# Four pairs a group multiplied by C on ScalarE, and VectorE's pairs in halves: a group-norm, gate and Mamba kernel on eight cores

## The chip, the cores and the metric

One Trainium2 chip, eight cores, one program on all of them; each core takes two of the sixteen batches and all weights, and nothing is exchanged. The time is that of the slowest core in microseconds (us), as the median of several executions.

## The reference, cut to what matters

Two residual layers on x of 16 x 64 x 64 x 256. Layer 0 is a group norm, a softmax gate and a residual. Layer 1 is a group norm and a Mamba block over sequences of 64 steps, in which nearly all of the time goes:

```python
dt = softplus(einsum('btr,dr->btd', dt_in, W_dt) + b_dt)      # d: 512 channels
dA = exp(einsum('btd,ds->btds', dt, A))                       # s: 16 states
dBu = einsum('btd,bts->btds', dt * xc, Bm)
h = dA_t * h + dBu_t                                          # scan over t
y = einsum('bds,bs->bd', h, C_t)
y = (y + xc * D_skip) * silu(z)
out = rmsnorm(einsum('btd,cd->btc', y, W_out)) * ln_w + res
```

## The kernel before

A core works through its two batches one after the other. A batch has 4096 tokens (64 sequences of 64 steps), taken in 8 groups of 512 tokens (`GT`). Channels lie on partitions, tokens along the free axis. In a group the 16 states times 4 blocks of 128 channels are 64 units, taken as 32 pairs (`PAIRS`): pair w is one state for two channel blocks, a tile of 128 x 1024. Pairs 0 to 15 are channel blocks 0 and 1, pairs 16 to 31 are blocks 2 and 3. Each pair goes through five engines:

- ScalarE writes the decay, two exponentials of 128 x 512, into one of two PSUM slots `hbank[:, w % 2]`. It may do so for pair w once slot w - 2 has been read for the last time.
- GpSimd writes the drive, `u` times a row of B (`drive`, three buffers).
- VectorE scans decay and drive into states with one `tensor_tensor_scan` (L1530), in place in PSUM, or into the SBUF tile `prod` if GpSimd will multiply.
- The states are multiplied by the row of C, which a DMA has broadcast to all partitions (`c_sb`). VectorE does it for 22 pairs (L1538), GpSimd for the ten in `POOL_PAIRS` (L1315, `multiply_by_c`, issued two pairs after the scan).
- TensorE turns the product and adds it to `ybank`: 8 matmuls of 128 x 128 with the identity (L860, `add_states`). It runs one pair behind.

Each engine has its own queue and order, written out by hand. Into the steps of the pairs are spread, at positions numbered v = 2w and 2w + 1, the projections and the convolution of the next group and the output of the last one: the tables `XC_PE`, `CONV_PE`, `Z_PE`, `OUT_PE` for TensorE, `XC_ACT`, `Z_ACT`, `OUT_ACT`, `SILU_ACT`, `ZSILU_ACT`, `SOFTPLUS_ACT` for ScalarE. For VectorE `OUT_DVE` and `GATE_DVE` name pairs: `scale_output` (L1480) and the gates (L1497) stand between scan and product, `add_residual` (L1486) after the product. `U_POOL` puts the products `u` of the next group (L1293) into GpSimd's queue. The queue of SyncE issues the broadcasts of the B and C rows in the order of the pairs.

In TensorE's step w the parts of `project` and `output` for v = 2w, 2w + 1 stand ahead of the sum of pair w - 1. If pair w - 1 is VectorE's, the sum of a GpSimd pair w - 2 follows it at once. `silu` of the next group's `xc` (L1170) is in ScalarE's step 22, `z_silu` (L1180) in step 6, each between two table loads; the softplus of `dt` (L1152) in steps 28 and 31.

Of the kernel before, what the change touches and what calls it, by code (L numbers as in the profile page):

```python
# [64 lines left out]
Z_PE = (14, 24, 34, 46)  # L65
XD_PE = 48
DT_PE = (54, 54, 60, 60)
OUT_PE = (8, 18, 28, 38)
# [41 lines left out]
POOL_PAIRS = (1, 4, 7, 10, 13, 17, 20, 23, 26, 29)  # L110
NP = len(POOL_PAIRS)
ND = PAIRS - NP
# [6 lines left out]

def dve_prods(w):  # L120

    if w < 0:
        return dve_prods(w + PAIRS) - ND
    return sum(not by_pool(u) for u in range(w))
# [9 lines left out]
def summed_through(w):  # L134

    return w + 1 + by_pool(w)
# [46 lines left out]
def build(nc, x, w123, b123, win_t, conv_w, conv_b, wxp, wdt_t, b_dt, a_log, d_skip, wout_t, ln_w,  # L183
# [7 lines left out]
    with ctx:  # L191
# [102 lines left out]
        gt4 = sb("gt4", [P, 5, TILES])  # L294
        ssq = sb("ssq", [P, GTILES])
        lms = sb("lms", [P, GTILES])
        rms = sb("rms", [P, GTILES])
        sqj = sb("sqj", [P, C])
# [88 lines left out]
        s_h = sem("h_ready")  # L387
        s_pr = sem("prod_ready")
        s_pp = sem("pool_prod_ready")
        s_sum = sem("sum_done")  # L390
# [35 lines left out]
        def _(sp):  # L426
# [148 lines left out]
        def _(pe):  # L575
# [105 lines left out]
            def prologue(n, q):  # L681
# [16 lines left out]
                pe.wait_ge(s_xdd, n + 1)  # L698
                for i in range(DK):
                    nc.tensor.matmul(psum[:, 1 + i, :], wdt[:, i * P:(i + 1) * P], xd, start=True,  # L700
                                     stop=True).then_inc(s_dtf, 1)
                for i in range(DK):
# [3 lines left out]
                    mm.then_inc(s_zf, 1)  # L706
                    if i == 2:

                        pe.wait_ge(s_dt, n * DK + 1)
# [4 lines left out]
                                                    + [(DT_PE[i], ("dt", i)) for i in (1, 3)])]  # L714

            def second_bank_free(who, n, outp):
# [12 lines left out]
                elif kind == "z":  # L729
                    pe.wait_ge(s_zd, n * DK + (i + 1))  # L730
                else:
                    pe.wait_ge(s_dt, n * DK + (i + 1))

            def project(v, n, q, outp):
# [24 lines left out]
                if XD_PE <= v < XD_PE + DK:  # L759
# [6 lines left out]
                    if k == DK - 1:  # L766
                        mm.then_inc(s_xdf, 1)
                for i in steps(DT_PE, v):
# [96 lines left out]

            def sums(n, w):

                if not by_pool(w):
                    pe.wait_ge(s_pr, n * ND + (dve_prods(w + 1) + PROD_CREDIT))
                    add_states(n, w)  # L870
                    if w % NS and by_pool(w - 1):
                        pe.wait_ge(s_pp, n * NP + (pool_prods(w) + POOL_CREDIT))
                        add_states(n, w - 1)

# [48 lines left out]
        def _(act):  # L923
# [166 lines left out]
            def prologue(n, q):  # L1090
# [16 lines left out]
                for i in range(DK):  # L1107
                    softplus(n, q, i, psum[:, 1 + i, :])
                exp_ln_table()
# [7 lines left out]

            def project(v, n, q, first):


                for i in steps(CONV_ACT, v):
# [533 lines left out]
```

## Time and profile before

| | |
|---|---|
| median of 3 runs | 2201.38 us (2198.46 to 2209.26) |
| the profiled execution, its own time | 2193.86 us |
| its span on the slowest core | 2192.1 us (cores: 2179.1 to 2192.1) |
| busy over the span: VectorE, GpSimd | 2004.3 us (91%), 1689.3 us (77%) |
| ScalarE, TensorE (matmul), TensorE (weights) | 1482.3 us (68%), 1436.5 us (66%), 979.2 us (45%) |
| scans, 512 of 128 x 1024 | 803.9 + 364.9 us |
| products by C: VectorE 352, GpSimd 160 | 430.5 us, 376.8 us |
| drive products, 512, GpSimd | 1196.5 us |
| decays, 1024 exponentials, ScalarE | 665.0 us |

The span covers the start (loading and group norm of the first batch), the softmax of layer 0 for each batch, and 16 groups of layer 1. The first group of a batch has no output work of a group before it; the last of a batch has no projections of a group after it, and in batch 0 the loading and turning of batch 1's x beside it. Busy shares are means over all of this; the rows shown further on are from one middle group, which starts with the scan of pair 0 at 480.47 us, and from the last group of batch 0 (about 1013 to 1127 us).

### The profile page before, as it was taken

The numbers are of one execution on the slowest core, as the hardware profiler recorded it, in microseconds if no ns is written. First come the engines' busy times: TensorE is split into PE (matmuls) and PEld (weight loads), VectorE is DVE, ScalarE is ACT, GpSimd is POOL, SyncE is SP. The second block draws the span as 40 slices with busy tenths as digits, with TensorE's granted clock in tenths as the row PEclk, the third lists the DMA queues.
The fourth block names the chain that finished last, engine by engine and source line by source line (L and its number), as shares of the span: only waits on it lengthen the run. The fifth ranks groups of instructions, "written<-read, shape, count | busy, mean of one in ns | idle before, by whom it ended". The sixth has DMA issues, their size and how long they took to land.

```text
span 2192.1 us, 21609 instructions; the slowest of 8 cores (2179.1 to 2192.1 us)
## 1 busy us (share of the span) xinstructions
PE 1436.5 (66%) x7092; PEld 979.2 (45%) x7092; DVE 2004.3 (91%) x1381; ACT 1482.3 (68%) x2179; POOL 1689.3 (77%) x836
## 2 busy tenths in 40 slices
PE   5000677878787878786660037778878787878755
PEld 2000345555455555555540024555545455555544
DVE  3799599999999999999889977999999999999997
ACT  3797357676767676767769926676776767676743
POOL 0000499999999999999830037999999999999995
PEclk9555899999999999998885569999999999999978
DMA  6100155555555554558840004455656555556553
GB/s 148 47 0 0 33 170 165 154 167 166 178 155 168 168 174 156 166 164 194 189 126 10 0 0 145 157 164 156 176 160 167 163 178 163 166 168 162 171 163 92
DMA packets 171161, 298.45 MB, mean 136 GB/s; under 512 B 20248, under 2 KB 38168, under 8 KB 170024
## 3 DMA queue, kind: packets, MB, share of 16 engines
q1 hardware_dynamic: 171048, 297.07, 46.8%
q8 instruction: 56, 0.92, 0.2%
q14 instruction: 57, 0.47, 0.1%
HBM read 287.46 MB, written 9.54 MB: 135 GB/s over the span
## 4 chain that ended last, share of the span: by engine, by line
DVE 38%; POOL 21%; issue 20%; ACT 10%; DMA 5%; PE 5%; SPq 1%; DVEq 0%; POOLq 0%; ACTq 0%
DVE psum L1530 21%; POOL drive L1326 12%; DVE prod L1530 7%; ACT arena L1068 6%; POOL prod L1315 6%; DVE arena L1408 6%; DMA arena<-bc_rows 2%; DVE prod L1538 2%; POOL xT L1343 2%; DMA bc_rows<-arena 1%; PE psum L616 1%; POOL arena L1293 1%; ACT psum L1227 1%; DVE arena L1497 1%; ACT arena L1080 1%
## 5 line engine op out<-in xcount | busy, mean ns | idle before, releaser
L1326 POOL TENSOR_TENSOR drive<-arena 128x1024 f32<-128x1024 f32 x512 | 1196.5, 2363 | 24.3 <-DMA arena<-bc_rows 19.7
L1227 ACT ACTIVATE psum<-arena,amat 128x512 f32<-128x512 f32 x1024 | 665.0, 682 | 413.2 <-DVE prod L1538 338.9
L1530 DVE TENSOR_TENSOR_SCAN psum<-psum,drive 128x1024 f32<-128x1024 f32 x352 | 803.9, 2284 | 46.1 <-POOL drive L1326 42.1
L860 PE MATMUL psum<-ident,prod 128*128 128x128 f32 x4096 | 584.5, 298 | 322.0 <-DVE prod L1538 315.9
L860 PEld LDWEIGHTS psum<-ident,prod 128*128 128x128 f32 x4096 | 503.1, 154 | 499.7 <-DVE prod L1538 477.7
L1538 DVE TENSOR_TENSOR prod<-psum,arena 128x1024 f32<-128x1024 f32 x352 | 430.5, 1223 | 39.7 <-DMA arena<-bc_rows 3.0
L1315 POOL TENSOR_TENSOR prod<-prod,arena 128x1024 f32<-128x1024 f32 x160 | 376.8, 2355 | 22.1 <-DVE prod L1530 21.4
L1530 DVE TENSOR_TENSOR_SCAN prod<-psum,drive 128x1024 f32<-128x1024 f32 x160 | 364.9, 2281 | 1.7 <-POOL drive L1326 0.8
L1343 POOL TENSOR_TENSOR xT<-xT,arena 128x512 f32<-128x512 f32 x32 | 39.3, 1267 | 376.9 <-DVE arena L1443 376.9
L1408 DVE CUSTOM_DVE_ANT_0 arena<-arena 128x4096 f32<-128x4096 f32 x64 | 280.8, 4422 | 14.5 <-ACT arena L1068 13.0
L1068 ACT ACTIVATE arena<-arena,nm,x1c 128x4096 f32<-128x4096 f32 x64 | 242.7, 3792 | 12.0 <-DVE num L1408 11.9
L647 PE MATMUL psum<-ident,gt 128*128 128x128 f32 x128 | 20.3, 331 | 295.8 <-DVE gt L1437 293.9
L754 PE MATMUL psum<-raw,cdiag 128*128 128x512 f32 x448 | 209.1, 593 | 1.5 <-ACT raw L1135 1.5
L647 PEld LDWEIGHTS psum<-ident,gt 128*128 128x128 f32 x128 | 19.4, 242 | 296.7 <-issue 152.8
L1293 POOL TENSOR_TENSOR arena<-arena 128x512 f32<-128x512 f32 x64 | 81.0, 1277 | 53.5 <-ACT arena L1152 53.5
L782 PE MATMUL psum<-win,arena 128*128 128x512 f32 x224 | 107.5, 603 | 2.6 <-DVE osb L1486 2.6
L808 PE MATMUL psum<-wout,arena 128*128 128x256 f32 x448 | 108.0, 385 | 0.0
L746 PE MATMUL psum<-arena,win 128*128 128x512 f32 x224 | 105.4, 593 | 0.0
L754 PEld LDWEIGHTS psum<-raw,cdiag 128*128 128x128 f32 x448 | 77.2, 190 | 62.8 <-issue 60.9
L808 PEld LDWEIGHTS psum<-wout,arena 128*128 128x128 f32 x448 | 84.3, 194 | 20.8 <-issue 11.5
L926 ACT ACT_TABLE_LOAD x61 | 78.3, 1283 | 7.0 <-DVE w3r L1563 5.9
L853 PEld LDWEIGHTS psum<-ddiag,arena 128*128 128x128 f32 x512 | 76.9, 235 | 13.6 <-issue 6.7
(147 smaller groups left out, 1374.4 us busy)
## 6 DMA issues: line engine op xcount, KB each, us to landing
arena<-bc_rows SPq DMA_DIRECT2D x1024, 256.0 KB, 4.1
arena<-x SPq DMA_DIRECT2D x32, 256.0 KB, 9.4
arena<-x_rows SPq DMA_DIRECT2D x8, 1024.0 KB, 6.9
out<-osb SPq DMA_DIRECT2D x32, 256.0 KB, 4.2
win<-win_t SPq DMA_DIRECT2D x1, 1024.0 KB, 12.2
bc_rows<-arena SPq DMA_DIRECT2D x16, 64.0 KB, 3.4
wout<-wout_t SPq DMA_DIRECT2D x1, 512.0 KB, 4.5
wx<-wxp SPq DMA_DIRECT2D x1, 256.0 KB, 8.7
```

What stands on the lines that cost most here:

```text
L746: mm = nc.tensor.matmul(pbank[:, 0, :], win[:, h, i * P:(i + 1) * P], g2[:, h, :], start=(h == 0), stop=(h == CC - 1))
L754: mm = nc.tensor.matmul(seq(pbank[:, 0, :]), cdiag[:, i, tap, :], raw[:, i, :, tap:tap + T], start=(tap == 0), stop=(tap == TAPS - 1))
L782: mm = nc.tensor.matmul(pbank[:, 1, :], g2[:, h, i * P:(i + 1) * P], win[:, h, DI:2 * DI], start=(h == 0), stop=(h == CC - 1))
L808: nc.tensor.matmul(bank[:, 0:C], yg[:, yg_slot(q, k), i * P:(i + 1) * P], wout[:, k, :], start=(k == 0), stop=(k == DK - 1))
L860: last = nc.tensor.matmul(ybank[:, kk, m * P:(m + 1) * P], prod[:, w % SLOTS, kk, m * P:(m + 1) * P], ident[:], start=False, stop=(w % NS ...
L1068: nc.scalar.activation(ee[:, i % 2, :], x0b, ACT.Exp, bias=nm[:, 2, i:i + 1], scale=x1c[:, i:i + 1], accum_out=den[:, i:i + 1]).then_inc(s ...
L1227: nc.scalar.activation(hbank[:, w % 2, kk, :], dt_sb[:, q, k, :], ACT.Exp, scale=amat[:, k, s:s + 1]).then_inc(s_da, 1)
L1315: nc.gpsimd.tensor_tensor(pair, pair, c_sb[:, w % 4:w % 4 + 1, :].to_broadcast([P, 2, GT]), ALU.mult).then_inc(s_pp, 1)
L1326: nc.gpsimd.tensor_tensor(drive[:, (n * PAIRS + w) % DRIVES, :, :], u_sb[:, q, 2 * half:2 * half + 2, :], b_sb[:, w % 4:w % 4 + 1, :].to_b ...
L1408: nc.vector.tensor_tensor_reduce(out=ee[:, i % 2, :], in0=ee[:, i % 2, :], in1=x2b, scale=1.0, scalar=0.0, op0=ALU.mult, op1=ALU.add, accu ...
L1530: nc.vector.tensor_tensor_scan(wide(state), wide(decay), wide(drive[:, (n * PAIRS + w) % DRIVES, :, :]), 0.0, ALU.mult, ALU.add).then_inc( ...
L1538: nc.vector.tensor_tensor(prod[:, w % SLOTS, :, :], decay, c_sb[:, w % 4:w % 4 + 1, :].to_broadcast([P, 2, GT]), ALU.mult).then_inc(s_pr, 1)
```

## The change

- Four pairs a group, 4, 9, 14 and 23 (`TURNED_PAIRS`), are multiplied by C in another way. VectorE scans them into `prod`. TensorE turns the states, 8 transposes of 128 x 128, into the decay's PSUM slot (`turn_states`). Now tokens lie on partitions, and C of one state is one number a partition: ScalarE scales with it in four activations of 128 x 256 from PSUM back to `prod` (`turned_times_c`). TensorE adds these with two identity matmuls of 512 columns (`add_turned_states`), after the sum of pair w + 1. ScalarE's step w + 2 does the scaling first and then the exponentials of pair w + 2, into the same slot.
- `POOL_PAIRS` shrinks from ten to seven (1, 7, 12, 17, 20, 26, 29); VectorE multiplies 21 instead of 22.
- The columns of C: four small transposes of `xd` and one copy on ScalarE a group (`c_columns`, at v = 54, or in the prologue). The C rows of turned pairs are no longer broadcast.
- A VectorE pair with nothing between scan and product becomes four instructions of 512 columns: scan, scan, product, product (`pair_in_halves`). The first half scan waits for the first exponential alone. Pairs 0, 5, 10, 15, 16 and 24 of a middle group stay whole.
- Moved: `z_silu` from v = 12 to 6, the last z projection from 46 to 38 (its copy from 48 to 40), the last output block from 38 to 44 on TensorE, 40 to 46 on ScalarE, pair 21 to 24 on VectorE. The squares of the output go to `osb` instead of `sqj`.

```diff
-Z_PE = (14, 24, 34, 46)
+Z_PE = (14, 24, 34, 38)
+CT_PE = 54
+CT_ACT = 54
-OUT_PE = (8, 18, 28, 38)
+OUT_PE = (8, 18, 28, 44)
-ZSILU_ACT = 12
+ZSILU_ACT = 6
-Z_ACT = (16, 26, 36, 48)
+Z_ACT = (16, 26, 36, 40)
-OUT_ACT = (10, 20, 30, 40)
-OUT_DVE = (5, 10, 15, 21)
+OUT_ACT = (10, 20, 30, 46)
+OUT_DVE = (5, 10, 15, 24)
-POOL_PAIRS = (1, 4, 7, 10, 13, 17, 20, 23, 26, 29)
+POOL_PAIRS = (1, 7, 12, 17, 20, 26, 29)
+TURNED_PAIRS = (4, 9, 14, 23)
...
+            def turn_states(n, w):
+                pe.wait_ge(s_h, n * PAIRS + (w + 1 + H_CREDIT))
+                for m in range(GTILES):
+                    for kk in range(2):
+                        last = nc.tensor.transpose(wide(hbank[:, w % 2, :, :])[:, (2 * m + kk) * P:(2 * m + kk + 1) * P],
+                                                   prod[:, w % SLOTS, kk, m * P:(m + 1) * P], ident[:])
+                last.then_inc(s_tu, 1)
+
+            def add_turned_states(n, w):
+                pe.wait_ge(s_ts, GTILES * (n * NTU + turned_pairs(w + 1)))
+                states = wide(prod[:, w % SLOTS, :, :]).rearrange("p (m k e) -> p k m e", m=GTILES, k=2)
+                for kk in range(2):
+                    last = nc.tensor.matmul(ybank[:, kk, :].rearrange("p (m e) -> p m e", m=GTILES), ident[:],
+                                            states[:, kk, :, :], start=False, stop=(w % NS == NS - 1),
+                                            skip_group_check=True)
+                last.then_inc(s_sum, 1)
...
             def sums(n, w):
-                if not by_pool(w):
+                if turned_pair(w):
+                    turn_states(n, w)
+                if by_vector(w):
                     pe.wait_ge(s_pr, n * ND + (dve_prods(w + 1) + PROD_CREDIT))
                     add_states(n, w)
...
+                    if w % NS and turned_pair(w - 1):
+                        add_turned_states(n, w - 1)
...
+            def turned_times_c(n, q, w):
+                act.wait_ge(s_tu, n * NTU + turned_pairs(w + 1))
...
+                for m in range(GTILES):
+                    nc.scalar.activation(states[:, m * 2 * P:(m + 1) * 2 * P], turned[:, m * 2 * P:(m + 1) * 2 * P],
+                                         ACT.Copy, scale=c_cols[:, q, m, w % NS:w % NS + 1]).then_inc(s_ts, 1)
...
+                def pair_in_halves(w):
+                    slot = hbank[:, w % 2, :, :]
+                    for kk in range(2):
+                        dve.wait_ge(s_da, n * UNITS + (2 * w + kk + 1))
...
+                        nc.vector.tensor_tensor_scan(slot[:, kk, :], slot[:, kk, :],
+                                                     drive[:, (n * PAIRS + w) % DRIVES, kk, :], 0.0, ALU.mult,
+                                                     ALU.add).then_inc(s_h if kk else s_ha, 1)
...
+                    dve.wait_ge(s_ha, first_halves[0])
+                    nc.vector.tensor_tensor(prod[:, w % SLOTS, 0, :], slot[:, 0, :], c_sb[:, w % 4, :], ALU.mult)
+                    dve.wait_ge(s_h, n * PAIRS + (w + 1 + H_CREDIT))
+                    nc.vector.tensor_tensor(prod[:, w % SLOTS, 1, :], slot[:, 1, :], c_sb[:, w % 4, :],
+                                            ALU.mult).then_inc(s_pr, 1)
```

## Rows read from the trace of the kernel before

**Rows 1.** Busy us (instructions) by window: a middle group, the last of batch 0.
```profile
core 2: us, PE busy (x) PEld busy (x) DVE busy (x) ACT busy (x) POOL busy (x), PEclk, DMA share, GB/s
480.47:585.43 104.96, 85.22 (x428) 57.07 (x427) 102.15 (x67) 73.52 (x117) 103.12 (x51) 0.95 0.54 166
1013.00:1127.00 114.00, 77.72 (x433) 59.66 (x432) 97.91 (x70) 75.11 (x184) 93.01 (x43) 0.86 0.89 207
```

**Rows 2.** VectorE's groups of instructions in the middle group: busy us, mean ns.
```profile
L1538 DVE TENSOR_TENSOR prod<-psum,arena 128x1024 f32<-128x1024 f32 x22 | 26.9, 1223 | 2.3
L1497 DVE TENSOR_TENSOR arena<-psum,arena 128x512 f32<-128x512 f32 x4 | 2.5, 676 | 0.0
```

**Rows 3.** VectorE's timeline: start us, duration us, line, operation, tiles [idle before].
```profile
480.47 2.30 DVE L1530 TENSOR_TENSOR_SCAN psum<-psum,drive 128x1024 f32<-128x1024 f32 x1 [0.51 <-POOL drive L1326]
...
485.00 2.28 DVE L1530 TENSOR_TENSOR_SCAN prod<-psum,drive 128x1024 f32<-128x1024 f32 x1
487.19 2.27 DVE L1530 TENSOR_TENSOR_SCAN psum<-psum,drive 128x1024 f32<-128x1024 f32 x1
489.60 1.23 DVE L1538 TENSOR_TENSOR prod<-psum,arena 128x1024 f32<-128x1024 f32 x1
490.74 2.29 DVE L1530 TENSOR_TENSOR_SCAN psum<-psum,drive 128x1024 f32<-128x1024 f32 x1
...
494.30 2.28 DVE L1530 TENSOR_TENSOR_SCAN prod<-psum,drive 128x1024 f32<-128x1024 f32 x1
496.50 2.27 DVE L1530 TENSOR_TENSOR_SCAN psum<-psum,drive 128x1024 f32<-128x1024 f32 x1
...
500.51 2.29 DVE L1530 TENSOR_TENSOR_SCAN psum<-psum,drive 128x1024 f32<-128x1024 f32 x1
```

**Rows 4.** GpSimd's timeline at the end of the middle group.
```profile
568.64 2.35 POOL L1315 TENSOR_TENSOR prod<-prod,arena 128x1024 f32<-128x1024 f32 x1
...
575.57 2.51 POOL L1293 TENSOR_TENSOR arena<-arena 128x512 f32<-128x512 f32 x2
...
582.95 7.01 POOL L1326 TENSOR_TENSOR drive<-arena 128x1024 f32<-128x1024 f32 x3
```

**Rows 5.** VectorE's timeline there: the scans of pair 26 and of the next pair 0.
```profile
566.22 2.28 DVE L1530 TENSOR_TENSOR_SCAN prod<-psum,drive 128x1024 f32<-128x1024 f32 x1
...
585.43 2.30 DVE L1530 TENSOR_TENSOR_SCAN psum<-psum,drive 128x1024 f32<-128x1024 f32 x1 [0.51 <-POOL drive L1326]
```

**Rows 6.** ScalarE's timeline: exponentials of pairs 3; 6, 7; 22, 23.
```profile
487.31 1.30 ACT L1227 ACTIVATE psum<-arena,amat 128x512 f32<-128x512 f32 x2 [0.83 <-DVE prod L1530]
...
496.62 1.30 ACT L1227 ACTIVATE psum<-arena,amat 128x512 f32<-128x512 f32 x2
...
502.46 1.30 ACT L1227 ACTIVATE psum<-arena,amat 128x512 f32<-128x512 f32 x2
...
549.45 1.30 ACT L1227 ACTIVATE psum<-arena,amat 128x512 f32<-128x512 f32 x2 [0.89 <-DVE prod L1530]
...
555.53 1.30 ACT L1227 ACTIVATE psum<-arena,amat 128x512 f32<-128x512 f32 x2
```

**Rows 7.** TensorE's timeline: the sums of two pairs, two convolution taps, one sum.
```profile
509.96 1.97 PE L860 MATMUL psum<-ident,prod 128*128 128x128 f32 x16 [0.99 <-DVE prod L1538]
511.77 1.88 PE L754 MATMUL psum<-raw,cdiag 128*128 128x512 f32 x4
513.52 1.09 PE L860 MATMUL psum<-ident,prod 128*128 128x128 f32 x8
```

**Rows 8.** ScalarE's groups of instructions in the middle group: busy us, mean ns.
```profile
L1227 ACT ACTIVATE psum<-arena,amat 128x512 f32<-128x512 f32 x65 | 42.3, 682 | 26.1 <-DVE prod L1538 21.0 <-DVE prod L1530 4.9
L1135 ACT ACTIVATE raw<-psum 128x512 f32<-128x512 f32 x4 | 2.3, 587 | 2.2 <-PE psum L746 2.2
L1126 ACT ACTIVATE arena<-psum,cb 128x512 f32<-128x512 f32 x3 | 2.0, 674 | 1.6 <-PE psum L754 1.6
L1186 ACT ACTIVATE sqj<-psum 128x256 f32<-128x256 f32 x4 | 1.5, 368 | 0.2 <-PE psum L812 0.2
```

More of the change, by code:

```diff
@@ L106, with turned_pair, by_vector, turned_pairs @@
 SUM_LAG = 1
-POOL_PAIRS = (1, 4, 7, 10, 13, 17, 20, 23, 26, 29)
+POOL_PAIRS = (1, 7, 12, 17, 20, 26, 29)
+TURNED_PAIRS = (4, 9, 14, 23)
 NP = len(POOL_PAIRS)
-ND = PAIRS - NP
+NTU = len(TURNED_PAIRS)
+ND = PAIRS - NP - NTU
 def by_pool(w):
     return w % PAIRS in POOL_PAIRS
+def turned_pair(w):
+    return w % PAIRS in TURNED_PAIRS
+def by_vector(w):
+    return not by_pool(w) and not turned_pair(w)
+def turned_pairs(w):
+    if w < 0:
+        return turned_pairs(w + PAIRS) - NTU
+    return sum(turned_pair(u) for u in range(w))
+def c_rows(w):
+    return sum(not turned_pair(u) for u in range(w % 4, w + 1, 4))
+C_ROWS = tuple(c_rows(PAIRS - 4 + i) for i in range(4))
 def dve_prods(w):
@@ L123, in dve_prods @@
         return dve_prods(w + PAIRS) - ND
-    return sum(not by_pool(u) for u in range(w))
+    return sum(by_vector(u) for u in range(w))
 def pool_prods(w):
@@ L134, in summed_through @@
 def summed_through(w):
-    return w + 1 + by_pool(w)
+    return w + 1 + (not by_vector(w))
 RC = NG // 2
@@ L706, in prologue @@
                     mm.then_inc(s_zf, 1)
+                    if i == 1:
+                        pe.wait_ge(s_ct, n + 1)
                     if i == 2:
@@ L1116, in first_z, with c_columns @@
                     nc.scalar.activation(zs_sb[:, q, i, :], psum[:, (6, 7, 0, 1)[i], :], ACT.Copy).then_inc(s_zd, 1)
+            def c_columns(n, q, bank):
+                act.wait_ge(s_ctf, n + 1)
+                if n > 1:
+                    act.wait_ge(s_ts, GTILES * (n - 1) * NTU)
+                nc.scalar.activation(c_cols[:, q, :, :],
+                                     bank[:, 0:GTILES * 2 * NS].rearrange("p (m s i) -> p m s i", m=GTILES, i=2)[:, :, :, 1],
+                                     ACT.Copy).then_inc(s_ct, 1)
+            def turned_times_c(n, q, w):
+                act.wait_ge(s_tu, n * NTU + turned_pairs(w + 1))
+                if turned_pairs(w + 1) == 1:
+                    act.wait_ge(s_ct, n + 1)
+                turned = wide(hbank[:, w % 2, :, :])
+                states = wide(prod[:, w % SLOTS, :, :])
+                for m in range(GTILES):
+                    nc.scalar.activation(states[:, m * 2 * P:(m + 1) * 2 * P], turned[:, m * 2 * P:(m + 1) * 2 * P],
+                                         ACT.Copy, scale=c_cols[:, q, m, w % NS:w % NS + 1]).then_inc(s_ts, 1)
             def project(v, n, q, first):
+                if v == CT_ACT:
+                    c_columns(n, q, pbank[:, 1, :])
                 for i in steps(CONV_ACT, v):
@@ L1185, in square @@
                 act.wait_ge(s_of, n * GTILES + (i + 1))
-                nc.scalar.activation(sqj[:], bank[:, 0:C], ACT.Square, accum_out=ssq[:, i:i + 1]).then_inc(s_sq, 1)
+                if i == 0:
+                    act.wait_ge(s_st, n * 32 + STORE_CREDIT)
+                nc.scalar.activation(osb[:, i, :], bank[:, 0:C], ACT.Square, accum_out=ssq[:, i:i + 1]).then_inc(s_sq, 1)
             def log_mean(i, n):
@@ L1521, in step @@
                 for w in range(PAIRS):
                     half, s = divmod(w, NS)
+                    if by_vector(w) and not something_between(w):
+                        pair_in_halves(w)
+                        if following is not None:
+                            ahead(w, following)
+                        continue
                     dve.wait_ge(s_da, n * UNITS + (2 * w + 2))
                     dve.wait_ge(s_db, n * PAIRS + (w + 1 + DRIVE_CREDIT))
-                    if by_pool(w):
+                    if not by_vector(w):
```

57 lines of the change are left out of this document (47 added, 10 removed).

## The prediction, made before the run

> **What bounds the kernel now.** I read the busy shares by window first. In one middle group (start of the scan of pair 0 to the same point a group later, 104.96 us) VectorE is busy for 102.15 us and GpSimd for 103.12; ScalarE has 73.5 and TensorE 85.2 [rows 1]. Two engines sit on the edge, so I then read VectorE's own timeline for gaps. It has one: 0.51 us ahead of the scan of pair 0, waiting for the drive product of GpSimd [rows 3]. Successive unrelated VectorE instructions overlap a little, so I count from start to start. A plain vector pair (scan, product) takes 487.19 to 490.74, 3.55 us; a scan alone 494.30 to 496.50, 2.20; a pair with output work between 496.50 to 500.51, 4.01; a pair with two gates 480.47 to 485.00, 4.53 [rows 3]. The scan to its own product is 2.41 (487.19 to 489.60): 0.21 more than to an unrelated instruction, because the product waits for the scan to be written.
>
> The end of a group belongs to GpSimd. Its product for pair 26 begins at 568.64, as the scan of 26 ends, and then run the drives of 29 and 30, two `u` products, the drive of 31, the product of 29 and the drive of the next pair 0, without a pause up to 585.3; the scan of pair 0 starts at 585.43 [rows 4, 5]. VectorE alone would be there 0.5 earlier. All of this work remains in the changed kernel: 26 and 29 stay with GpSimd. So from the end of scan 26 to scan 0, some 16.9 us, nothing can be gained, and only pairs 0 to 26 count: 480.47 to 568.42 (566.22 + 2.20), 87.95 us [rows 3, 5].
>
> **VectorE's part of the change.** GpSimd's pairs go from 10 to 7, four are turned, VectorE keeps 21. Of pairs 0 to 26, ten are then scan alone (10 x 2.20 = 22.0), four have output work (5, 10, 15, 24: 4 x 4.01 = 16.04), two have gates (9.06) and eleven run in halves. No row shows a half scan. The half product has one: the gate of 512 columns lasts 0.676 against 1.223 for 1024 [rows 2]; with the overlap of 0.09 (489.60 + 1.23 against 490.74 [rows 3]) it occupies 0.59. A scan occupies 2.20 for 1024 columns, so a half takes from 1.10 (no fixed part) to 1.22 (all of the 0.12 that the product shows as its fixed part, and no overlap). I take 1.13, the product's fixed 0.06 from start to start. A pair in halves is 2 x 1.13 + 2 x 0.59 = 3.44: the first product now stands between the second scan and its product, which hides the 0.21, and two more instructions cost 0.12. Eleven are 37.8. Sum 84.9, so 3.0 us a group are to be had if nothing waits. The GpSimd relief (3 x 2.35 = 7.1 us a group) gives nothing by itself: its only tight stretch is the tail above.
>
> Here the product of 489.60 gives way to the next scan 0.09 before its own end [rows 3]. The Trainium skill (VectorE: DVE Perf Modes, Rules for kernel authors) says otherwise: the drain comes after every VectorE operation regardless, so the number of operations is to be kept small. By the overlap a pair in halves costs 3.44; by that rule it would be some 3.8 and the halving a loss. The row decides the sum, and the rule is weighed as rival 2.
>
> **What is added to the other engines.** For a turned pair w: VectorE scans into SBUF, TensorE turns the states into the decay's own PSUM slot (8 transposes), ScalarE scales them into SBUF (4 activations of 256 columns), and only then may it write the decay of pair w+2 there. TensorE adds them later by two wide matmuls.
> - TensorE: 8 transposes are the form of today's sums, 1.09 us [rows 7]. A wide matmul of 512 columns is two records; two such take 1.75 (511.77 to 513.52 [rows 7]), against 0.93 for the eight additions that they replace. So about 1.9 us more a turned pair, 7.6 a group, on 85 of 105: enough room on the mean.
> - ScalarE: 256 columns from PSUM last 0.368, and an operand by partition adds 0.09 (0.674 against 0.587 at 512 columns), 0.46; less the overlap of 0.06 (two exponentials in 1.30, each 0.682), 0.40 [rows 6, 8]. Bounds 0.31 (no such charge) and 0.46 (no overlap). Four take 1.6, 6.5 a group on 73.5.
> - The columns of C: four small transposes and one copy, on a ScalarE that idles for 31 of 105 us [rows 1], with the softplus only a step later; nothing there, and 0.3 a group if it is in the way. In each batch's prologue they are in the open: I charge 0.8, twice, between 0.3 and 1.5.
> - Four C rows fewer are broadcast, the squares go to `osb` behind a store wait that VectorE had anyway: nothing.
>
> **Where that chain ends last.** Times from the start of the scan before it, with a semaphore hop of 0.04 (485.00 + 2.28 to 487.31 [rows 3, 6]).
> - Pairs 9 and 14. Pair 8 (13) in halves ends at 3.44, its product is written at 3.53. In order on TensorE: the sums of two pairs, 1.81 (509.96 to 511.77), two convolution taps, 1.75, the transposes, 1.09 [rows 7]: 3.57 + 4.65 = 8.22. The scan itself ended at 5.72, so the taps and the double sum are the late thing. ScalarE to 9.89, its first exponential to 10.57. VectorE is through scan 9 and pair 10 at 3.44 + 2.20 + 4.01 = 9.65, and waits 0.96 for pair 11, which needs one exponential. Pair 16 is not in halves and needs both: 11.23, a wait of 1.58.
> - Pairs 4 and 23: TensorE is nearly in time; the chain is through at 13.6 against 13.5 (pair 6) and 13.2 against 13.8 (pair 25). Nothing.
> - `z_silu` moved to pair 3. The exponentials of 3 start 0.12 after scan 2 [rows 3, 6], those of 4 come 5.84 later (496.62 to 502.46) and last 1.30: 7.30 with the hop [rows 6]. VectorE is there at 2 x 3.44 = 6.88: 0.42. Before, it lay beside a pair with output work (4.01 + 3.55), which hid it.
> - `silu` stays, but its cover (output work at pair 21) goes to pair 24: 0.12 + 6.08 (549.45 to 555.53 [rows 6]) + 1.34 = 7.54 against 6.88: 0.66.
>
> New waits 0.96 + 1.58 + 0.42 + 0.66 = 3.6 against 3.0 saved: a middle group is longer by 0.6, twelve of them by 7. With the activation's bounds the two first waits are 0.4 lower or 0.2 higher each; with the half scan at 1.10 or 1.22 the saving is 3.6 or 1.0 (and the waits of 0.42 and 0.66 change against it).
>
> **The other groups.** The first group of each batch has no output work, so pairs 10 and 15 cover 0.57 less each: +1.8 each, 3.6. The last of batch 1 has no convolution ahead of the turning and no GpSimd tail: -2.2. The last of batch 0 loads and turns the next batch as well; its window shows ScalarE and TensorE at 75 and 78 of 114 us, and a DMA share of 0.89 [rows 1]. The waits there are others' already; I charge +3, between 0 and 8. Prologues +1.6. Sum 7 + 3.6 - 2.2 + 3 + 1.6 = 13; the last digits are rough, and I say 12. On the profiled execution that is 2192.1 + 12 = 2204 of span, 2206 with the 1.8 around it; the median shown lies 7.5 above that execution, so 2201.4 + 12 = 2213.
>
> **Rivals.**
> 1. *The turning is hidden.* If TensorE does the transposes as the scan ends (the taps done before), the waits of 0.96 and 1.58 shrink to about nothing and 0.1; the table waits of 1.1 remain. Then a group gains 1.9, fourteen 27 us: 2174; with these hidden too 2160. For it: TensorE idles for some 20 us of a middle group [rows 1]. Against it: taps and sums stand ahead of the transposes in TensorE's order. It decides when the chain shortens by 1 us or more. 0.27, of which 0.06 ends within 0.5%.
> 2. *Halves cost their full length*: no instruction starts before the one ahead has drained, so a pair is 2 x 1.22 + 2 x 0.68 = 3.80 and no better than 3.55. Eleven pairs give back 3.9, the tail (four halves and a scan, 17.4) passes GpSimd's 16.9, the two table waits vanish: 3.9 a group worse than before, 2256. Against it the overlap in rows 3. It decides from 3.6 a pair on. 0.07. This is what the rule of the Trainium skill named above would make of the change.
> 3. *TensorE becomes late everywhere.* At the lower level of the clock its 4.65 us ahead of ScalarE would be nearer 9. The granted clock of the middle group is 0.95 and 0.86 in the last group of batch 0 [rows 1], so some groups would meet it; 1.5 us a group is 21 on top: 2234. For it: 9% more work. 0.13.
>
> **How the numbers follow.** The forecast has 0.50, its own range 2203 to 2224, 0.27 of it within 0.5% and 0.23 beyond; 0.03 is left for no effect. About 0.5% (11 us) is what a measurement of this kernel can tell from no change. Faster 0.21; same 0.27 + 0.06 + 0.03 = 0.36; slower 0.23 + 0.07 + 0.13 = 0.43. The range 2178 to 2244 leaves out the fully hidden case and most of the second rival.
>
> **What would show it.** In the changed profile: a middle group of 105.5 us; half scans of 1.22 us standing 1.13 apart; VectorE waits ahead of the scans of pairs 4, 11, 16 and 23, all for ScalarE's exponentials, the longest at 16; the transposes of pairs 9 and 14 starting about 1.4 us after their scan ends; scan 26 to scan 0 still 16.9. I am wrong if the waits at 11 and 16 are absent or if the halves are over 3.6.

## The result, and the profile after

The changed kernel takes 2206.42 us (median of 20 runs, 2203.03 to 2262.73) against 2198.68 for the kernel before beside it (20 runs, 2192.21 to 2214.91): ratio 1.0036, 95% interval 1.0020 to 1.0051. It is slower by 8 us, within the 0.5% that I had set as the bound of no change. The forecast was 2213, or 12 us above the kernel before. Of the two outcomes on this side it had given the larger chance, 0.43, to a kernel slower by more than 0.5%, and 0.36 to no change. In some executions of every kernel the cores of one die or both show a lower granted clock and take some per cent longer: the medians given here contain them, the ratios leave them out, so kernels are compared by their ratios.

The profiled execution of the changed kernel has spans of 2192.1 to 2208.3 us, mean 2198.0; those of the kernel before have mean 2187.5. So I account for 10.5 us here. I cut each core's execution at the starts of the scans of pairs 0 and 16, which stand ahead of the gates, and in the last group of a batch at that of pair 31, and took the median of the eight cores:

| stretch | before | after | measured | predicted |
|---|---|---|---|---|
| start to pair 16 of the first group | 320.97 | 324.66 | +3.7 | |
| from there to the next pair 0 | 52.09 | 51.61 | -0.5 | +2.6 with the line above |
| six middle groups, batch 0 | 630.00 | 630.57 | +0.6 | +3.5 |
| last group, batch 0, to pair 31 | 56.99 + 55.53 | 56.42 + 60.56 | +4.5 | +3 |
| from there: softmax, prologue, to pair 16 of the first group, batch 1 | 264.37 | 266.57 | +2.2 | |
| from there to the next pair 0 | 52.07 | 51.61 | -0.5 | +2.6 with the line above |
| six middle groups, batch 1 | 630.39 | 630.92 | +0.5 | +3.5 |
| last group, batch 1, to pair 31 | 101.31 | 102.57 | +1.3 | -2.2 |
| the rest | 22.47 | 21.86 | -0.6 | |

The lines add up to 11.2 (medians, where the 10.5 are means). The sum is right to a few microseconds, and some of that is luck: the middle groups, where the forecast put 7, give 1, and the two last groups, where it put 1, give 6.

**The middle group.** The windows of a middle group and of the last of batch 0 in the changed kernel, on core 7, columns as in [rows 1]:

```profile
686.64:791.64 105.00, 91.35 (x446) 61.52 (x445) 101.04 (x96) 78.99 (x134) 96.50 (x48) 0.94 0.52 156
1016.00:1130.00 114.00, 83.37 (x432) 60.05 (x430) 90.43 (x91) 77.40 (x193) 79.05 (x37) 0.87 0.73 185
```

Against [rows 1] GpSimd falls from 103.1 to 96.5, ScalarE rises from 73.5 to 79.0, TensorE from 85.2 to 91.4, and the group is as long as it was. VectorE is busy for 1.1 us less. Its timeline in that group, with every wait over 0.1 us:

```profile
686.64 2.30 DVE L1675 TENSOR_TENSOR_SCAN psum<-psum,drive 128x1024 f32<-128x1024 f32 x1 [1.05 <-POOL drive L1439]
...
693.36 2.32 DVE L1648 TENSOR_TENSOR_SCAN psum<-psum,drive 128x512 f32<-128x512 f32 x2
695.59 0.67 DVE L1655 TENSOR_TENSOR prod<-psum,arena 128x512 f32<-128x512 f32 x1
696.18 0.67 DVE L1657 TENSOR_TENSOR prod<-psum,arena 128x512 f32<-128x512 f32 x1
696.78 2.34 DVE L1648 TENSOR_TENSOR_SCAN psum<-psum,drive 128x512 f32<-128x512 f32 x2
...
700.65 2.29 DVE L1675 TENSOR_TENSOR_SCAN prod<-psum,drive 128x1024 f32<-128x1024 f32 x1 [0.37 <-ACT psum L1340]
...
722.84 2.35 DVE L1648 TENSOR_TENSOR_SCAN psum<-psum,drive 128x512 f32<-128x512 f32 x2 [0.62 <-ACT psum L1340]
...
739.47 2.30 DVE L1675 TENSOR_TENSOR_SCAN psum<-psum,drive 128x1024 f32<-128x1024 f32 x1 [1.29 <-ACT psum L1340]
...
762.75 2.29 DVE L1675 TENSOR_TENSOR_SCAN prod<-psum,drive 128x1024 f32<-128x1024 f32 x1 [0.60 <-ACT psum L1340]
...
772.41 2.27 DVE L1675 TENSOR_TENSOR_SCAN prod<-psum,drive 128x1024 f32<-128x1024 f32 x1
...
791.64 2.30 DVE L1675 TENSOR_TENSOR_SCAN psum<-psum,drive 128x1024 f32<-128x1024 f32 x1 [1.07 <-POOL drive L1439]
```

A pair in halves takes 3.42 (693.36 to 696.78). The new waits stand ahead of pairs 4, 11, 16 and 23, all for exponentials; with the overlap of 0.08 added to each they delay the scans by 0.45, 0.70, 1.37 and 0.68, together 3.2. The time from scan 0 to the end of scan 26 is 772.41 - 686.64 + 2.20 = 87.97, as before (87.95, [rows 3, 5]): what the halves and the pairs taken from VectorE's products save, 3.2, the waits take. From there to the next scan 0 it is 17.03, against 17.01 before [rows 5], and the wait for GpSimd has doubled from 0.51 [rows 3] to 1.05: VectorE arrives earlier, and GpSimd's tail hasn't moved.

What is late ahead of pair 16, on TensorE and on ScalarE. The scan of pair 14 starts at 731.88 and ends at 734.08:

```profile
732.02 1.97 PE L913 MATMUL psum<-ident,prod 128*128 128x128 f32 x16 [0.84 <-DVE prod L1657]
733.82 1.88 PE L803 MATMUL psum<-raw,cdiag 128*128 128x512 f32 x4
735.54 1.03 PE L924 MATMUL psum<-ident,prod 128*128 128x128 f32 x8
```
```profile
736.68 1.57 ACT L1220 ACTIVATE prod<-psum,c_cols 128x256 f32<-128x256 f32 x4 [2.42 <-PE psum L924]
738.12 2.54 ACT L1340 ACTIVATE psum<-arena,amat 128x512 f32<-128x512 f32 x4
```

The sums of two pairs (13 and 12) and two convolution taps stand ahead of the transposes, which start 1.46 after the states are there. The sums end about when the scan does; the taps are what is late. ScalarE has idled for 2.42 when it may scale. Its four activations take 1.44 from start to start, 0.36 each.

**The first groups.** They have no output work on VectorE or TensorE. TensorE and VectorE of core 0 at pairs 14 and 16 of the first:

```profile
311.65 3.48 PE L913 MATMUL psum<-ident,prod 128*128 128x128 f32 x16 [2.79 <-DVE prod L1657]
314.97 1.89 PE L803 MATMUL psum<-raw,cdiag 128*128 128x512 f32 x4
```
```profile
320.62 2.30 DVE L1675 TENSOR_TENSOR_SCAN psum<-psum,drive 128x1024 f32<-128x1024 f32 x1 [3.41 <-ACT psum L1340]
```

The double sum, behind 2.79 us of idleness, takes 3.48 instead of 1.97: from 311.65 to 314.97 the granted clock is 0.53, in the 5 us after it 1.00. The transposes start about 3.0 after the states are there (2.9 to 3.1 on all cores and in both batches) instead of 1.46. The wait ahead of pair 16 is 3.4, where the forecast's terms for this group, 1.58 and 0.57 less cover, make 2.15.

**The last group of batch 0.** On core 0, TensorE and VectorE (pair 25):

```profile
1090.38 3.60 PE L659 MATMUL psum<-xT,w3s 128*12 128x512 f32 x8
1093.92 1.09 PE L924 MATMUL psum<-ident,prod 128*128 128x128 f32 x8
```
```profile
1097.23 2.35 DVE L1648 TENSOR_TENSOR_SCAN psum<-psum,drive 128x512 f32<-128x512 f32 x2 [4.25 <-ACT psum L1340]
```

Matmuls of the next batch's x rows stand ahead of the transposes of pair 23. The wait ahead of pair 25 is 4.25 on all eight cores; in the kernel before VectorE doesn't wait at that pair.

**The last group of batch 1.** On core 0, TensorE and VectorE (pair 16), and the window of this half group on core 7:

```profile
2114.68 3.68 PE L913 MATMUL psum<-ident,prod 128*128 128x128 f32 x16 [4.52 <-DVE prod L1657]
2118.14 1.92 PE L924 MATMUL psum<-ident,prod 128*128 128x128 f32 x8
```
```profile
2122.95 2.30 DVE L1675 TENSOR_TENSOR_SCAN psum<-psum,drive 128x1024 f32<-128x1024 f32 x1 [2.72 <-ACT psum L1340]
```
```profile
2068.00:2123.00 55.00, 34.12 (x174) 26.23 (x174) 50.84 (x47) 32.47 (x55) 50.96 (x25) 0.78 0.56 173
```

TensorE has no projections here: it is busy for 34 of 55 us, and the granted clock is 0.78. On core 0 the double sum, behind 4.52 us of idleness, and the transposes are at the lower of the clock's two levels, 1.2 GHz: 3.68 instead of 1.97, and 1.92 instead of 1.03. The double sum and the transposes together take 5.4 us from the start of the one to the end of the other. That is longer than what I had charged with two convolution taps between them (4.65), and the wait ahead of pair 16 is 2.72 instead of gone. The eight cores differ: it is 2.72 on four, 2.22 on one and 1.49 to 1.55 on three, whose transposes of pair 14 take 1.04. The wait ahead of pair 11 is 2.05 on all but one.

### The profile page after: what moved, and what is told of

It is laid out like the page before. It is cut to its first block, busy times and chain, and to the rows that moved or that the text cites. A ratio compares the mean times of both kernels' runs of the same rounds, so it can differ in the third digit from the quotient of the medians.

```text
span 2208.3 us, 22885 instructions; the slowest of 8 cores (2192.1 to 2208.3 us)
## 1 busy us (share of the span) xinstructions
PE 1549.3 (70%) x7412; PEld 1042.5 (47%) x7412; DVE 1987.8 (90%) x1861; ACT 1570.4 (71%) x2451; POOL 1582.3 (72%) x788
## 4 chain that ended last, share of the span: by engine, by line
DVE 32%; ACT 20%; PE 15%; issue 15%; POOL 11%; DMA 6%; SPq 1%; DVEq 0%; POOLq 0%; ACTq 0%
DVE prod L1675 8%; ACT arena L1152 6%; DVE arena L1521 6%; DVE psum L1648 6%; POOL drive L1439 5%; ACT psum L1340 5%; PE psum L913 5%; DVE psum L1675 4%; DVE prod L1657 3%; POOL prod L1428 3%; DMA arena<-bc_rows 2%; ACT prod L1220 2%; PE psum L803 2%; POOL xT L1456 2%; DVE prod L1683 2%
## 5 line engine op out<-in xcount | busy, mean ns | idle before, releaser
L913 PE MATMUL psum<-ident,prod 128*128 128x128 f32 x3584 | 517.0, 299 | 222.7 <-DVE prod L1657 165.5
L913 PEld LDWEIGHTS psum<-ident,prod 128*128 128x128 f32 x3584 | 449.4, 155 | 366.9 <-DVE prod L1657 249.3
L1648 DVE TENSOR_TENSOR_SCAN psum<-psum,drive 128x512 f32<-128x512 f32 x496 | 577.7, 1210 | 26.9 <-ACT psum L1340 23.1
L1675 DVE TENSOR_TENSOR_SCAN prod<-psum,drive 128x1024 f32<-128x1024 f32 x176 | 401.3, 2280 | 17.9 <-ACT psum L1340 16.8
L1428 POOL TENSOR_TENSOR prod<-prod,arena 128x1024 f32<-128x1024 f32 x112 | 264.0, 2358 | 65.3 <-DVE prod L1675 64.6
L1675 DVE TENSOR_TENSOR_SCAN psum<-psum,drive 128x1024 f32<-128x1024 f32 x88 | 201.1, 2285 | 72.7 <-ACT psum L1340 43.5
L1220 ACT ACTIVATE prod<-psum,c_cols 128x256 f32<-128x256 f32 x256 | 100.5, 475 | 138.9 <-PE psum L924 138.9
L1655 DVE TENSOR_TENSOR prod<-psum,arena 128x512 f32<-128x512 f32 x248 | 166.5, 672 | 1.4 <-DMA arena<-bc_rows 1.2
L1657 DVE TENSOR_TENSOR prod<-psum,arena 128x512 f32<-128x512 f32 x248 | 167.5, 675 | 0.0
L933 PE MATMUL psum<-prod,ident 128*128 128x512 f32 x256 | 123.3, 605 | 2.6 <-ACT prod L1220 2.6
L1683 DVE TENSOR_TENSOR prod<-psum,arena 128x1024 f32<-128x1024 f32 x88 | 106.8, 1213 | 0.3
```

The costliest lines, as they stand in the source:

```text
L913: last = nc.tensor.matmul(ybank[:, kk, m * P:(m + 1) * P], prod[:, w % SLOTS, kk, m * P:(m + 1) * P], ident[:], start=False, stop=(w % NS ...
L1428: nc.gpsimd.tensor_tensor(pair, pair, c_sb[:, w % 4:w % 4 + 1, :].to_broadcast([P, 2, GT]), ALU.mult).then_inc(s_pp, 1)
L1648: nc.vector.tensor_tensor_scan(slot[:, kk, :], slot[:, kk, :], drive[:, (n * PAIRS + w) % DRIVES, kk, :], 0.0, ALU.mult, ALU.add).then_inc ...
L1655: nc.vector.tensor_tensor(prod[:, w % SLOTS, 0, :], slot[:, 0, :], c_sb[:, w % 4, :], ALU.mult)
L1657: nc.vector.tensor_tensor(prod[:, w % SLOTS, 1, :], slot[:, 1, :], c_sb[:, w % 4, :], ALU.mult).then_inc(s_pr, 1)
L1675: nc.vector.tensor_tensor_scan(wide(state), wide(decay), wide(drive[:, (n * PAIRS + w) % DRIVES, :, :]), 0.0, ALU.mult, ALU.add).then_inc( ...
```

## The experiments

Ten kernels, each timed against the kernel before on its own chip; ratios are to that. The lengths of middle groups are a sixth of the six in a row, median of the cores.

**1. The transposes first.** In TensorE's step w the turning of pair w - 1 comes first. For pairs 9 and 14 this moves two taps behind it; the double sum is in the step before and stays ahead.

```diff
             def sums(n, w):
-                if turned_pair(w):
-                    turn_states(n, w)
...
                 for w in range(PAIRS):
                     half, s = divmod(w, NS)
+                    if w and turned_pair(w - 1):
+                        turn_states(n, w - 1)
```

> The changed kernel with one thing moved: TensorE turns the states of pair w-1 at the start of its step w, ahead of the projection and convolution parts of that step. My theory (the waits at pairs 11 and 16 come from two convolution taps, 1.75 us, that stand ahead of the transposes): the transposes of pairs 9 and 14 start about 1.4 us earlier, the waits of 0.6 and 1.3 us at pairs 11 and 16 go to 0 and at most 0.1, a middle group goes from 105.0 to about 103.2 us, and with the first groups of each batch the time is 22 to 28 us shorter than the changed kernel's: 0.991 to 0.994 of the kernel before. Rival (TensorE's load as such, not its order): TensorE now idles for the scan instead, the taps come later and what follows them waits in their place; then a middle group stays within 0.3 us of 105.0 and the ratio at 1.003.

2177.93 us, 0.9886 [0.9861, 0.9911]; a middle group is 103.58, in quiet groups 103.45. TensorE as the scan of pair 9 ends (718.91; then the taps), and the only wait that VectorE's timeline shows between pairs 5 and 22:

```profile
718.91 1.09 PE L924 MATMUL psum<-ident,prod 128*128 128x128 f32 x8
719.84 3.60 PE L803 MATMUL psum<-raw,cdiag 128*128 128x512 f32 x8
```
```profile
740.77 1.29 DVE L1610 TENSOR_TENSOR arena<-psum,arena 128x512 f32<-128x512 f32 x2 [0.33 <-PE psum L933]
```

In the middle groups the transposes start 0.14 after the states are there, and the waits for exponentials ahead of 11 and 16 are gone. One of 0.33 is new: the gates after pair 16 read sums that end with the two wide additions of the turned states. The waits of 0.37 (pair 4), 0.60 (23) and 1.05 (scan 0) stay. So it is the order on TensorE, two taps of 1.75 us, and not the turning that took the gain. A middle group is 0.3 to 0.4 longer than I expected. Of the profiled execution (mean of the cores 2170.9, 27 us less than the changed kernel, within the 22 to 28 that I expected) the twelve middle groups give 19; the stretch from pair 31 of batch 0's last group to pair 16 of batch 1's first is 262.5 instead of 266.6. The ratio falls by more, 1.5%, and lies below the 0.991 that I gave as its end; the profiles don't show where the rest is.

It also tells order from clock. In the last group of batch 0 the wait ahead of pair 25 falls from 4.25 to 0.56:

```profile
1079.60 2.35 DVE L1648 TENSOR_TENSOR_SCAN psum<-psum,drive 128x512 f32<-128x512 f32 x2 [0.56 <-ACT psum L1340]
```

In the last group of batch 1 there are no taps to move: the double sum takes 3.68 on seven of the eight cores, the transposes of pair 14 start 1.41 after the states are there on these, and the waits stay, 0.8 to 1.2 ahead of pair 11 and 1.5 to 2.7 ahead of 16.

**2. The same, and GpSimd's pair 26 becomes 25.** `POOL_PAIRS = (1, 7, 12, 17, 20, 25, 29)`, so that its product starts earlier.

> The same as the run with the turning first, and GpSimd's pair 26 exchanged for 25. My theory (the end of a group is GpSimd's, 17.0 us from the end of scan 26 to the next scan 0, with a wait of 1.06 us ahead of it, whatever VectorE does): starting GpSimd's last chain one pair earlier takes most of that 1.06 away, a middle group of about 102.2 us, 0.984 to 0.987 of the kernel before. Rival (the chain of B rows through the DMA, which is issued behind GpSimd's product, ends last there): the wait ahead of scan 0 stays at about 1 us and the time is that of the run with the turning first.

2163.99 us (2159.95 to 2171.23), 0.9827 [0.9798, 0.9857]; a middle group is 102.4, for 102.2 expected. The wait of 1.05 ahead of scan 0 is gone, and the rival, a chain of B rows through the DMA, falls. This is the fastest kernel of the study: 1.7% below the kernel before.

**3. No halves.** Every VectorE pair is one scan and one product.

```diff
-                    if by_vector(w) and not something_between(w):
+                    if False:
                         pair_in_halves(w)
```

> The changed kernel without the halves: all VectorE pairs are one scan and one product. My theory: a whole pair takes 3.55 against 3.42 us, eleven of them ahead of pair 26 cost 1.4 us; the two table waits (0.4 at pair 4, 0.6 at pair 23) give back 0.5 together; the tail stays GpSimd's. A middle group of about 105.9 us, 1.007 to 1.010 of the kernel before. Rival (the halves cost as much as they save, an instruction more being as dear as the wait it hides): no change, 1.003 to 1.004.

2243.32 us, 1.0184 [1.0156, 1.0213]; a middle group is 107.3 for 105.1, and the halves are worth 2.2 us a group, more than twice what I expected (2.0 between quiet groups, 107.0 for 105.0). VectorE's waits in a group of 107.04 us:

```profile
725.01 2.30 DVE L1675 TENSOR_TENSOR_SCAN psum<-psum,drive 128x1024 f32<-128x1024 f32 x1 [0.36 <-ACT psum L1340]
...
741.85 2.30 DVE L1675 TENSOR_TENSOR_SCAN psum<-psum,drive 128x1024 f32<-128x1024 f32 x1 [1.23 <-ACT psum L1340]
...
758.76 2.30 DVE L1675 TENSOR_TENSOR_SCAN psum<-psum,drive 128x1024 f32<-128x1024 f32 x1 [1.29 <-ACT psum L1340]
...
782.31 2.29 DVE L1675 TENSOR_TENSOR_SCAN prod<-psum,drive 128x1024 f32<-128x1024 f32 x1 [0.34 <-ACT psum L1340]
```

From scan 0 to scan 26 it takes 87.82 instead of 85.77. With the overlap as above the four delays there are 0.44, 1.31, 1.37 and 0.42, and 0.13 is left of the one at pair 4: 3.7 instead of 3.2. The one at pair 6 is new and that at pair 11 twice as long, since a whole scan needs both exponentials and a half scan the first alone. The other 1.6 are work, 0.14 for each of eleven pairs. The tail is as long as ever, 19.2 from scan 26 to the next scan 0 in both.

**4. The halves alone,** put into the kernel before (`pair_in_halves` for each VectorE pair with nothing between, nothing turned).

> The kernel before with the halves alone; nothing is turned, all tables as before. My theory: VectorE saves 0.13 us on each of thirteen pairs ahead of pair 26, 1.7 us a group, but GpSimd, busy for 103.1 us of a group of 104.96, takes over as the bound: about 104.2 us a group, 0.993 to 0.997 of the kernel before, with VectorE's waits for the drive up from 0.5 to about 1.5 us a group. Rival (the whole saving arrives): 103.2 us a group, 0.988 to 0.990. If halves cost their full length: 1.01 and more.

2190.83 us, 0.9956 [0.9927, 0.9985]; on cores 0 to 3 of its profile a middle group is 104.4, quiet ones 104.10. All but two of VectorE's waits in the middle groups there are for a drive product of GpSimd: 1.11 ahead of scan 0 and 0.48 ahead of pair 14 in nearly every group, 1.6 together for the 1.5 expected, and at times more, as in a group of 105.84:

```profile
529.73 2.35 DVE L1535 TENSOR_TENSOR_SCAN psum<-psum,drive 128x512 f32<-128x512 f32 x2 [0.90 <-POOL drive L1327]
```

VectorE with halves gets ahead of a GpSimd that still has ten products. Between quiet groups the halves are worth 0.9 us there (104.10 for 104.96) and 2.0 in the changed kernel (experiment 3), where GpSimd has seven; 1.6 of that is VectorE's own work.

**5. Filler matmuls in the last group of batch 1** (TensorE alone gets more to do, results unused), to see what the clock does there.

```diff
+                    if not proj and following is None:
...
+                        for _ in range(1 if turned_pair(w) else 2):
+                            nc.tensor.matmul(pbank[:, 0, :], ident[:], win[:, 0, 0:GT], start=True, stop=True)
```

> The changed kernel with work of no use added for TensorE: in the last group of the core's last batch, one or two matmuls of 512 columns with the identity at the end of each step, into a PSUM bank that nobody reads; outputs unchanged. My theory (in that group TensorE has little to do, its clock is granted at the lower level, the sums of two pairs take 3.7 us and the transposes 1.9 instead of 1.9 and 1.05, and VectorE waits 2.0 us at pair 11 and 2.7 at pair 16): with the filler the clock stays at the upper level, the two waits fall to about 0.2 and 0.7, and the last group (102.6 us, gates of pair 0 to the gates after pair 31) goes to about 99 us; the whole, one group of sixteen, 3 us shorter. Rival (the clock has nothing to do with it; the turning is late there because of its place in the order): waits unchanged or longer by the filler's 0.9 to 1.8 us, the group 102.6 to 105.

2212.46 us, 1.0060 [1.0037, 1.0083]. The window of the same half group, and the transposes of pair 9 on core 7:

```profile
2073.30:2129.00 55.70, 49.01 (x227) 30.98 (x226) 49.55 (x46) 32.06 (x55) 49.61 (x25) 0.94 0.51 159
```
```profile
2109.97 1.04 PE L924 MATMUL psum<-ident,prod 128*128 128x128 f32 x8
```

The clock rises from 0.78 to 0.94, the transposes take 1.04, the waits on core 7 fall from 2.05 to 0.38 (pair 11) and from 1.51 to 1.05 (16). On core 0 they fall from 2.04 to 0.36 and from 2.72 to 1.32. The rival, that the clock has nothing to do with it, falls. But the filler stands in the way itself: ahead of pairs 5, 6 and 25 waits of 2.47, 1.88 and 1.78 are new or longer, and the group is 106.75 instead of 102.57, where I expected 99. The clock's part is shown, this cure doesn't pay.

**6. `z_silu` back at v = 12.** `ZSILU_ACT = 12`.

> The changed kernel with z_silu back in its old place, v = 12, pair 6. My theory (a table switch of 4.5 us needs two pairs of VectorE's that cover it, and at pair 6 ScalarE is late already by the four scaling activations): the wait of 0.4 us at pair 4 goes, but the exponentials of pair 7 come only at about 5.9 us after those of pair 6 start, and VectorE waits 2 to 3 us there: a middle group of about 107.2 us, 1.012 to 1.018 of the kernel before. Rival (the move was not needed: the output work at pair 5 still covers it): a middle group 0.4 us shorter, 0.998 to 1.001.

2243.33 us, 1.0205 [1.0184, 1.0227]; a middle group is 107.9, for 107.2 expected. The wait ahead of pair 4 is gone, but ScalarE's two table loads and `z_silu` now follow the scaling of pair 4 and stand between the exponentials of pair 6 (724.08) and of pair 7 (729.94):

```profile
722.63 1.57 ACT L1220 ACTIVATE prod<-psum,c_cols 128x256 f32<-128x256 f32 x4 [2.43 <-PE psum L924]
724.08 1.32 ACT L1340 ACTIVATE psum<-arena,amat 128x512 f32<-128x512 f32 x2
725.42 1.28 ACT L1287 ACT_TABLE_LOAD   x1
726.72 1.91 ACT L1287 ACTIVATE arena<-arena 128x2048 f32<-128x2048 f32 x1
728.64 1.28 ACT L1010 ACT_TABLE_LOAD   x1
729.94 1.30 ACT L1340 ACTIVATE psum<-arena,amat 128x512 f32<-128x512 f32 x2
```
```profile
731.28 2.29 DVE L1675 TENSOR_TENSOR_SCAN prod<-psum,drive 128x1024 f32<-128x1024 f32 x1 [2.93 <-ACT psum L1340]
```

So the wait of 0.37 that the move brings is the price of avoiding 0.91 at pair 6 and 2.93 at pair 7.

**7. Experiment 2 with the output and z positions of the kernel before** (`Z_PE` 46, `OUT_PE` 38, `Z_ACT` 48, `OUT_ACT` 40, `OUT_DVE` 21), so that output work covers `silu` again.

> The turning first, pair 25 for 26 with GpSimd, and the last z projection and the last output block back in their old places (z at 46, output at 38, output work of VectorE at pair 21). My theory (the wait of 0.6 us at pair 23 is silu's table switch, whose cover was the output work at pair 21): that wait goes; pair 24 becomes one in halves and the turned chain of pair 23 then ends at most 0.2 us late at pair 25, so a middle group goes from 102.4 to 101.9 us and the time to 0.977 to 0.981 of the kernel before. Rival (the exchanged blocks make TensorE late for the convolution ahead of silu, or for the x_dbl projection): the wait moves to pair 22 or 23 and the group stays at 102.4 or above.

2180.99 us (2163.26 to 2223.66), 0.9847 [0.9826, 0.9868]; a middle group is 102.4, as in experiment 2. The wait at 23 has gone to pair 25:

```profile
758.41 2.29 DVE L1675 TENSOR_TENSOR_SCAN prod<-psum,drive 128x1024 f32<-128x1024 f32 x1 [0.57 <-ACT psum L1340]
```

Pair 25 is GpSimd's there, with a whole scan that needs both exponentials. My expectation of 101.9 left that out. By the ratio the kernel is not to be told from that of experiment 2.

**8. Experiment 7 with the filler of 5.**

> The run with all orders, with TensorE's filler in the last group as well. My theory: another 3 us shorter than it, 0.976 to 0.980 of the kernel before. Rival as for the filler alone: no gain, or up to 3 us longer.

2165.42 us, 0.9847 [0.9829, 0.9865]: no gain. The last group is 106.9, as in 5.

**9. A light filler,** two matmuls in steps 6, 7, 8, 11, 12, 13 of the last group of batch 1, away from the turned pairs' own steps.

```diff
+                    if not proj and following is None and w in (6, 7, 8, 11, 12, 13):
...
+                        for _ in range(2):
+                            nc.tensor.matmul(pbank[:, 0, :], ident[:], win[:, 0, 0:GT], start=True, stop=True)
```

> The changed kernel with less of TensorE's filler: two matmuls of 512 columns at the end of the steps 6, 7, 8, 11, 12 and 13 of the very last group alone, where TensorE is idle for 3 to 4.5 us at a time, and none right ahead of a turning. My theory: the clock at the turnings of pairs 9 and 14 stays at the upper level, the transposes take 1.05 us, the waits at pairs 11 and 16 fall from 2.0 and 2.7 us to about 0.4 and 1.0 as with the heavy filler, and the waits that the heavy filler made at pairs 5, 6 and 25 stay away: the first half of the last group (pair 0 to pair 16, 54.5 us where the clock was low) goes to about 51.5 us. The whole, 3 us in 2200, is at the edge of what a ratio can tell. Rival (steps 6 to 13 alone don't keep the clock up): no change in that stretch.

2208.48 us, 1.0034 [0.9999, 1.0069]. The first half of the last group takes 50.6 to 51.7 on the eight cores, against 52.8 to 54.5 in the changed kernel. Its window, the transposes of pair 14 and the scan of pair 16 on core 7:

```profile
2073.50:2125.30 51.80, 38.10 (x193) 25.94 (x192) 49.46 (x47) 31.93 (x55) 49.47 (x25) 0.90 0.56 172
```
```profile
2121.29 1.09 PE L924 MATMUL psum<-ident,prod 128*128 128x128 f32 x8 [0.23 <-DVE prod L1680]
```
```profile
2125.27 2.30 DVE L1680 TENSOR_TENSOR_SCAN psum<-psum,drive 128x1024 f32<-128x1024 f32 x1 [0.62 <-ACT psum L1345]
```

With twelve matmuls that serve nothing, the granted clock is 0.90 and the half group 2.6 us shorter (51.4 for 54.0, medians of the cores). The whole kernel can't show 2 us: its interval is 8 us wide on either side. The waits ahead of pairs 11 and 16 are 1.09 and 0.62 here. At pair 11 the filler itself delays the double sum, which starts at 2104.90 where the product it needs is written at 2103.21. At pair 16 nothing on TensorE is late any more: the transposes run at the upper clock and start 0.13 after the states are there. I put the 0.62 left down to the cover that pair 15 lacks in this group: it has no output work and takes 3.42 instead of 4.01, 0.59 less.

**10. Experiment 2 with the light filler.**

> The turning first and pair 25 for 26 with GpSimd, with the light filler. My theory: the time of the run without the filler less about 2 us, 0.981 to 0.984 of the kernel before. Rival: no difference.

2166.32 us, 0.9837 [0.9802, 0.9871]: the first half of the last group falls from 53.6 to 50.8, the time is not to be told from experiment 2.

## Why the prediction came out as it did

- **The price of the halves: right.** 3.42 a pair, for 3.44. The page's mean of a half scan is 1210 ns, of the half products 672 and 675, and two half scans stand 2.23 from the first's start to the product (1.12 apart; I took 1.13). The rule of the Trainium skill (VectorE: DVE Perf Modes, Rules for kernel authors) that the drain comes after every operation, read as no overlap at all, would have made a pair 1.21 x 2 + 0.67 x 2 = 3.76. Here each instruction starts 0.08 to 0.1 before the one ahead has ended, and experiment 3 prices the halving as a gain. Rival 2 falls. (By the forecast's own terms the two more instructions cost 0.10, not 0.12; its 3.44 stands.)
- **The halves' second effect: only half seen.** I used it for pair 11, that a half scan starts at the first exponential. In experiment 3's expectation I dropped it, and that is what I was short by: the delays ahead of 6 and 11 grew by 1.05 together. The rest held, 1.6 of work for 1.4, and 0.6 given back by the two table waits for 0.5.
- **The four waits of a middle group: right in place and cause, a little long.** Predicted 0.42, 0.96, 1.58, 0.66 (3.6) at pairs 4, 11, 16, 23; measured 0.45, 0.70, 1.37, 0.68 (3.2). Most of the difference is one term, the scaling activation: 0.36 from start to start, where I took 0.40 between bounds of 0.31 and 0.46; four of them are 0.16 on each chain. The work came out at 84.8 (87.97 - 3.2) for 84.9.
- **Net of a middle group: mis-sized.** +0.6 predicted, 0.1 measured, because it is the small difference of two numbers of 3. Over twelve groups it was 7 against 1.
- **The tail: right.** 17.0 for 16.9 (the forecast's own rows give 17.0). Experiment 2 shows that it was a choice and not a limit: with pair 25 for 26 the wait of 1.05 goes. I called GpSimd's relief worth nothing because its only tight stretch was the tail. Experiment 4 shows a second one as soon as VectorE is faster: with ten products the halves meet a wait for the drive ahead of pair 14 as well.
- **First groups and prologues:** +3.2 and +1.7, for 2.6 each. The sum is near, the path isn't: the wait ahead of pair 16 is 3.4 for 2.15, because the double sum met the lower clock there (3.5 us); the second half of the group gives 0.5 back.
- **Last of batch 0:** +4.5 for 3 within 0 to 8. The place is one that I didn't name: the next batch's x rows ahead of pair 23's transposes. Experiment 1 takes 3.7 off that wait, but the half group only goes from 60.6 to 58.2, against 55.5 before; the rest stays open.
- **Last of batch 1: wrong in sign,** -2.2 predicted and +1.3 measured. The step that failed is "no convolution ahead of the turning", from which I took the waits at 11 and 16 to be gone; what the -2.2 is added up from it doesn't show. Two things were left out. It took TensorE's durations from a middle group, but here the granted clock is 0.78. The kernel before had a low clock in this half group too (0.73 on core 7), but no chain through TensorE that its scans waited for. Experiment 1 has the double sum and the late transposes still there with nothing else ahead of them, and experiments 5 and 9 raise the clock and shorten the waits. And I charged the missing output work at pairs 10 and 15 to the first groups but not here, where it is missing too: experiment 9 leaves 0.62 ahead of pair 16 for it. I had the clock as rival 3 and put it where TensorE has more work, while it acted where it has less: here and in the first groups.
- **Rival 1, the turning hidden,** was true of nothing in the changed kernel, and experiment 1 makes it true of the middle groups by moving two lines: the waits at 11 and 16 vanish, a middle group is 103.5 to 103.6, the kernel 1.1% faster than before. The forecast had taps and double sum as the late thing. The experiment shows that it is the taps: the double sum stayed ahead, and in a middle group it costs nothing.

Not settled: what the waits of 0.60 ahead of pair 23 and 0.37 ahead of pair 4 would give if both were hidden. No order tried here removes one without another appearing.

## What to carry to other kernels

When a round trip through a second and a third engine is put into a pipeline, its first link has to stand first in its engine's queue: here 1.75 us of matmuls for which nobody waited at that point stood ahead of 1 us for which ScalarE and VectorE did, and this alone decided between 0.4% slower and 1.1% faster. Count a saving only up to the next engine's tail: GpSimd's three fewer products could not shorten its tail until its last pair there was moved by one. And where an engine has little to do, take its durations from a stretch in which it also had little to do.

## What the runs showed of the hardware

- ScalarE, 256 columns from PSUM with an operand by partition: 475 ns each, but 0.36 us from start to start; the overlap is 0.11, more than the 0.06 of exponentials of 512 columns.
- TensorE, eight transposes: 1.03 to 1.09 at the upper clock, 1.91 to 1.97 at the lower; sixteen additions: 1.91 to 1.97 and 3.68. In the first half of the last group the granted clock was 0.78 where TensorE was busy for 34 of 55 us, 0.90 with the light filler (38 of 52), and 0.94 with the heavy one (49 of 56).
- VectorE: a scan of 1024 columns that starts right behind another instruction lasts 2.27 to 2.28, two of 512 columns 2.32 together. From the start of the scan to its product it is 2.41 for a whole pair [rows 3] and 2.23 for one in halves, the two half products take 0.05 more than the whole one, and that makes 0.13 of the 0.14 us a pair that experiment 3 shows.
